# An attention and feed-forward layer on one core: VectorE's masked product and head sum over four units instead of two, in different steps

## The diff under test

`own_pair` and `sum_pair` become `own_units` and `sum_units`, which do four units (128x512 elements) at once. All four rooms of the bank `ps_o` are used. The product stands in the steps with k % 4 == 1, the sum one step later (k % 4 == 2). The four reciprocal pieces of a block move from steps 26, 28, 30, 32 to 27, 28, 31, 32 (after 8m), so that in most of the program a step has one of product, sum and reciprocal. Block 12 keeps its steps, 25 to 28 after 96. The last four units are done as two pairs. `own` grows from 256 to 512 columns, and `s0` moves into a free part of the buffer `xr`. Counts on `own_ready` and `out_summed` follow.

```diff
@@ -140,6 +140,7 @@
         bhl = in_xr(2 * D, F16).rearrange("p (w n) -> p w n", w=2)
         pick = in_xr(P, F16)
         wo_sb = in_xr(D)
+        s0 = xr_flat[:, place[0]:place[0] + COLS // 2].bitcast(BF16)
         wv_by_d = in_xr(D)
         place[0] = 0
         land = in_xr(2 * 4 * 8 * QN).rearrange("p (s x y n) -> p s x y n", s=2, x=8, y=4)
@@ -160,10 +161,9 @@
         shift = sb("shift", [P, 2, CH], F32)
         neghalf = sb("neghalf", [P, 2 * CH], F32)
 
-        s0 = sb("s0", [P, COLS], BF16)
         mx = sb("mx", [P, COLS], BF16)
         mcol = sb("mcol", [P, 2, G], BF16)
-        own = sb("own", [P, 2, D], F32)
+        own = sb("own", [P, 4, D], F32)
 
         obd_flat = own[:, :, :].rearrange("p s n -> p (s n)")
         stats = obd_flat[:, 0:2 * CH * 6].rearrange("p (s t n) -> p s t n", s=2, t=CH)
@@ -900,7 +900,7 @@
 
             def add_high(m):
 
-                pool.wait_ge(out_summed, 4 * (m + 1))
+                pool.wait_ge(out_summed, 2 * (m + 1))
                 pool.wait_ge(land_in[m % 2], 16 * LOADS * (m // 2 + 1))
                 nc.gpsimd.tensor_tensor(block_of_att(m), block_of_att(m), landed(m, 0), ALU.add).then_inc(att_hi_added, 1)
 
@@ -1053,8 +1053,8 @@
                 pe.wait_ge(lo0_ready, n + 1)
                 pe.wait_ge(lo1_ready, n + 1)
 
-                wait(pe, own_ready, n // 2)
-                room = slice(P * (n % 2), P * (n % 2) + P)
+                wait(pe, own_ready, n // 4 + (n >= ALL - 2))
+                room = slice(P * (n % 4), P * (n % 4) + P)
                 for kh in range(KH):
                     for x, low in ((0, 0), (1, 0), (0, 1)):
                         for g in range(G):
@@ -1126,7 +1126,7 @@
                     pe.wait_ge(exp_ready, ALL)
                 if m == 3:
                     pe.wait_ge(mcol_ready, ALL)
-                    pe.wait_ge(own_ready, ALL // 2)
+                    pe.wait_ge(own_ready, ALL // 4 + 1)
                     pe.wait_ge(last_ready, 2)
                 for half in range(2):
                     wait(pe, y_sum_ready, half + 1 if m == 2 else 0)
@@ -1275,23 +1275,24 @@
                 nc.vector.tensor_tensor(probs[:, k // 8, 1, 0, k % 8, :], ps_y[:, :],
                                         probs[:, k // 8, 0, 0, k % 8, :], ALU.subtract).then_inc(lo0_ready, 1)
 
-            def own_pair(qb, k):
-
-                pair = (UNITS * qb + k) // 2
-                dve.wait_ge(pv_ready, 2 * pair + 2)
-                wait(dve, out_summed, pair)
-                nc.vector.tensor_tensor(own[:, :, :].rearrange("p s (q h) -> p (s q) h", h=HH),
-                                        ps_o[:, 0:2 * P].rearrange("p (q h) -> p q h", h=HH),
-                                        hmask[:, :].rearrange("p (o h) -> p o h", o=1).to_broadcast([P, 2 * QN, HH]),
+            def own_units(qb, k, n=4):
+
+                first = (k - n + 1) % 4
+                dve.wait_ge(pv_ready, UNITS * qb + k + 1)
+                wait(dve, out_summed, (UNITS * qb + k) // 4 + first // 2)
+                nc.vector.tensor_tensor(own[:, first:first + n, :].rearrange("p s (q h) -> p (s q) h", h=HH),
+                                        ps_o[:, P * first:P * first + P * n].rearrange("p (q h) -> p q h", h=HH),
+                                        hmask[:, :].rearrange("p (o h) -> p o h", o=1).to_broadcast([P, n * QN, HH]),
                                         ALU.mult).then_inc(own_ready, 1)
 
-            def sum_pair(qb, k):
-
-                dve.wait_ge(own_ready, (UNITS * qb + k) // 2 + 1)
-                if qb == 0 and k == 13:
+            def sum_units(qb, k, n=4):
+
+                first = (k - n + 1) % 4
+                dve.wait_ge(own_ready, (UNITS * qb + k) // 4 + first // 2 + 1)
+                if qb == 0 and k == 15:
                     dve.wait_ge(nat_out[1], 64)
-                nc.vector.tensor_reduce(attT[:, k - 1:k + 1, QN * qb:QN * qb + QN],
-                                        own[:, :, :].rearrange("p s (q h) -> p s q h", h=HH),
+                nc.vector.tensor_reduce(attT[:, k - n + 1:k + 1, QN * qb:QN * qb + QN],
+                                        own[:, first:first + n, :].rearrange("p s (q h) -> p s q h", h=HH),
                                         X_AXIS, ALU.add).then_inc(out_summed, 1)
 
             def denominators(m, piece):
@@ -1327,16 +1328,20 @@
                     elif not last:
                         maximum(qb + 1, 0)
                     for piece in range(4):
-                        m = stage_at(qb, k, (25 + piece, 26 + 2 * piece))
+                        m = stage_at(qb, k, (25 + piece, (27, 28, 31, 32)[piece]))
                         if m is not None:
                             denominators(m, piece)
                     if n == ALL - 2:
                         denominators(BG * NQB - 3, 0)
                     if n == ALL - 1:
                         denominators(BG * NQB - 3, 1)
-                    if k % 2 and unit(qb, k - 2):
-                        own_pair(*unit(qb, k - 2))
-                        sum_pair(*unit(qb, k - 2))
+                    if k % 4 == 1 and unit(qb, k - 2):
+                        own_units(*unit(qb, k - 2))
+                    if k % 4 == 2 and unit(qb, k - 3):
+                        sum_units(*unit(qb, k - 3))
+                    if n == ALL - 1:
+                        own_units(qb, k - 2, 2)
+                        sum_units(qb, k - 2, 2)
             key_low(nc, v, NCH - 1).then_inc(last_key_low, 1)
             v4, v_hi, v_lo = value_parts(v, NCH - 1)
             nc.vector.tensor_copy(v_hi, v4).then_inc(last_value_high, 1)
@@ -1364,7 +1369,7 @@
                 sums = block_of_att(BG * NQB - 1)[:, 4 * half:4 * half + 4]
                 added, spread = (bank[:, P * i:P * i + P].rearrange("p (x s b) -> p x b s", x=4, s=4) for i in range(2))
                 dve.wait_ge(back_ready, half + 1)
-                dve.wait_ge(out_summed, ALL // 2)
+                dve.wait_ge(out_summed, ALL // 4 + 1)
                 nc.vector.tensor_tensor(sums, sums, added, ALU.add).then_inc(last_added, 1)
                 dve.wait_ge(last_added, half + 1)
                 nc.vector.tensor_tensor(sums, sums, spread, ALU.mult).then_inc(last_ready, 1)
@@ -1384,8 +1389,8 @@
             add_rest(0)
             denominators(BG * NQB - 3, 3)
             turn(0)
-            own_pair(NQB - 1, UNITS - 1)
-            sum_pair(NQB - 1, UNITS - 1)
+            own_units(NQB - 1, UNITS - 1, 2)
+            sum_units(NQB - 1, UNITS - 1, 2)
             turn(1)
             finish(0)
             for piece in range(2):
```

## The program it belongs to

```python
xn = _layernorm(x)                                    # x: (16, 256, 128)
q, k, v = (proj(W, b) for ...)                        # (16, 16 heads, 256, 8)
content  = einsum('bhqd,bhkd->bhqk', q, k)
relative = einsum('bhqd,qkd->bhqk', q, rel_k[idx])
w = softmax((content + relative) / sqrt(8))
out = einsum('bhqk,bhkd->bhqd', w, v) + einsum('bhqk,qkd->bhqd', w, rel_v[idx])
x = x + (out @ Wo.T + bo) + ffn(xn)                   # ffn: relu(xn @ Wq1.T + b1) @ Wq2.T + b2, ternary weights
```

## Where the time went without the edit

| | us |
|---|---|
| three runs | 442.29, 440.11, 439.47 (median 440.11) |
| profiled execution, its own time | 441.06 |
| span of the profiled execution | 439.3 |
| granted TensorE clock, mean | 0.997 |
| first reduction to `mcol` (step 0), last one (step 127) | 90.75, 418.39 |

### Profiler output for the unedited kernel

One profiled execution on the slowest core, in us unless ns is written; L12 is line 12 of the kernel. 1 busy time (PEld: TensorE's weight loads), 2 busy tenths in 40 slices (PEclk: granted clock), 3 DMA queues, 4 the chain that ended last, 5 costly groups with the idle time before them and its releaser, 6 DMA issues.

```text
span 439.3 us, 24598 instructions
## 1 busy us (share of the span) xinstructions
PE 394.9 (90%) x10270; PEld 330.5 (75%) x10270; DVE 395.1 (90%) x755; ACT 398.2 (91%) x774; POOL 334.2 (76%) x403
## 2 busy tenths in 40 slices
PE   0778888888999999999999999999999999999975
PEld 0344554577888888888888888888888888888865
DVE  5789886678988899999899999999999999999996
ACT  2889999769999999999999999999999999999930
POOL 7366697646677878887888888888888888888770
PEclk9999999999999999999999999999999999999998
DMA  6625563693312525242424434361524242543597
GB/s 147 211 91 150 93 112 73 164 180 105 68 47 47 94 53 89 60 81 55 87 66 86 85 76 69 78 100 43 97 56 85 61 80 63 89 83 69 106 220 208
DMA packets 154246, 42.01 MB, mean 96 GB/s; under 512 B 118064, under 2 KB 151320, under 8 KB 154008
## 3 DMA queue, kind: packets, MB, share of 16 engines
q1 hardware_dynamic: 147024, 38.35, 42.7%
q10 hardware_dynamic: 7112, 2.10, 2.0%
HBM read 21.02 MB, written 16.27 MB: 85 GB/s over the span
## 4 chain that ended last, share of the span: by engine, by line
DVE 34%; PE 34%; issue 10%; ACT 1%; POOL 1%; DVEq 0%; POOLq 0%; ACTq 0%
DVE mcol L1314 16%; PE ps_s L1160 9%; DVE mx L1271 8%; PE ps_o L1062 7%; PE ps_t L1151 6%; DVE own L1283 5%; PE ps_r L1088 4%; DVE big L1275 3%; PE ps_s L1045 3%; PE ps_s L1040 2%; PE ps_s L1135 1%; POOL big L898 1%; ACT big L1235 0%; DVE attT L1293 0%; ACT s L1191 0%
## 5 line engine op out<-in xcount | busy, mean ns | idle before, releaser
L898 POOL TENSOR_TENSOR big<-p,big 128x512 f16<-128x512 f32 x128 | 148.5, 1160 | 54.0 <-ACT big L1235 50.4
L1045 PE MATMUL ps_s<-by_q_room,e 96*128 96x64 f16 x2048 | 103.1, 192 | 0.5 <-issue 0.5
L1040 PE MATMUL ps_s<-qbd,kst 96*128 96x128 f16 x1024 | 99.0, 218 | 1.7 <-PEq L313 1.2
L1314 DVE TENSOR_REDUCE mcol<-ps_t 128x4 bf16<-128x512 bf16 x128 | 87.9, 687 | 13.2 <-PE ps_t L1151 10.2
L1271 DVE TENSOR_TENSOR mx<-s,ps_s 128x512 bf16<-128x512 bf16 x128 | 86.8, 678 | 0.6 <-ACT s L1191 0.4
L1275 DVE TENSOR_TENSOR big<-ps_y,big 128x512 f16<-128x512 f32 x128 | 87.2, 681 | 0.0
L1045 PEld LDWEIGHTS ps_s<-by_q_room,e 96*128 96x128 f16 x2048 | 85.1, 97 | 0.7 <-issue 0.7
L1160 PE MATMUL ps_s<-negid,mcol 128*128 128x128 bf16 x1024 | 79.4, 220 | 6.7 <-DVE mcol L1314 1.0
L1191 ACT ACTIVATE s<-ps_s 128x512 bf16<-128x512 f32 x128 | 77.5, 606 | 7.9 <-PE ps_s L1045 7.1
L289 POOL COPY by_q_room<-qrel 96x256 uint32<-96x256 uint32 x128 | 78.1, 627 | 6.1 <-DMA qrel<-qr_dram 3.5
L1213 ACT ACTIVATE ps_y<-ps_s 128x512 f32<-128x512 f32 x128 | 75.8, 592 | 2.3 <-DVE big L1275 1.8
(11 more groups left out here) (128 smaller groups left out, 525.9 us busy)
## 6 DMA issues: line engine op xcount, KB each, us to landing
rel_dram<-xr SPq DMA_DIRECT2D x30, 256.0 KB, 3.2
xr<-rel_dram SPq DMA_DIRECT2D x60, 128.0 KB, 3.8
kst<-big SPq DMA_DIRECT2D x48, 64.0 KB, 2.0
qrel<-qr_dram SPq DMA_DIRECT2D x192, 16.0 KB
qbd<-q_dram SPq DMA_DIRECT2D x192, 16.0 KB
y_dram<-big SPq DMA_DIRECT2D x4, 512.0 KB, 3.1
big<-y_dram SPq DMA_DIRECT2D x4, 512.0 KB, 5.9
attT<-relv_dram SPq DMA_DIRECT2D x1, 1536.0 KB, 6.3
```

The costliest lines, as they stand in the source:

```text
L898: nc.gpsimd.tensor_tensor(probs[:, k // 8, 1, 1, k % 8, :], p32[:, k % 2, 1, :], probs[:, k // 8, 0, 1, k % 8, :], ALU.subtract).then_inc( ...
L1040: nc.tensor.matmul(bank[:, P * g:P * g + P], kst[:, g, S * k + P * kh:S * k + P * kh + P], rhs, start=(g == 0), stop=False, skip_group_che ...
L1045: ins = nc.tensor.matmul(bank.rearrange("p (h q j) -> p h q j", q=Q0, j=J)[:, :, q, :], e4[:, first:first + P], rhs.rearrange("p (h j) -> ...
L1314: nc.vector.tensor_reduce(mcol[:, k % 2, :], ps_tb, X_AXIS, ALU.max).then_inc(mcol_ready, 1)
```

## Measured

Run time went down by 1.1%.

The changed kernel takes 435.88 us (median of 4 runs, 434.22 to 437.31). The kernel before has a median of 440.4 us in 4 runs beside it. The ratio is 0.9887, with an interval from 0.9851 to 0.9922: faster by 1.1%, and the medians lie 4.5 us apart. Ratios and intervals leave out runs over 1.5% above the fastest of the same kernel, of which there is one, 438.15 us of e11_share_early. The forecast was 431.0, a gain of 9.1. The sign is right, but the gain is half the size. The time lies in the wide range (426.5 to 436) by 0.12 us, and outside the forecast's own of 429 to 433.

The account below looks back on a forecast made before the run. VectorE was taken to bound steps with a pair, a loop through VectorE and TensorE those with a reciprocal. Saving 9.65 less 0.5, 9.15 us, gave a median of 431.0 us; own range 429 to 433, wide range 426.5 to 436.

Parts of the forecast that it names:

- the forecast 2.40: Steps with a reciprocal: a loop through VectorE and TensorE takes 2.40 us, which holds whatever VectorE leaves out behind `maximum`.
- the product step's 2.47: Step with the wide product: it starts 1.87 us behind `mcol`, then takes 0.60 for itself, 2.47 in all.
- 49.98 of 50 us: ScalarE's busy time in a stretch of the main part, taken as no proof that it is full.
- VectorE's new cost: Wide product and sum on VectorE: 0.68 us and a spacing of 0.60 each; four steps need 9.48 us there.
- Rival C: Slower: wide product and sum spaced over 0.83 us; at 1.0, 10 us more, 450 us; chance 0.05.
- What is late next: ScalarE, five instructions a step: 9.80 us for four steps, the slowest engine, so four steps save 0.33 us.
- the term 9.65: Saving over steps 3 to 119: 29.25 times four steps at 0.33 us each, 9.65 us.
- The stops: Query loads stay on the clock while steps shorten: 0.5 us subtracted for a few blocks with no room left.
- rival D: Query loads decide: some 15 blocks give back up to 0.33 us each, saving 4.7, 435.4 us; chance 0.10.
- The tail: Steps 121 to 127: 16.41 us for six steps before, some 16.3 with the change, costed at nothing.
- Rival B: ScalarE is full now: VectorE's saving becomes waiting, time stays at 440, within 438 to 441; chance 0.10.
- Rival A: ScalarE keeps up; VectorE and TensorE set the pace at 9.67 for four steps: 427.1 us; chance 0.22.

Follow-up runs that it names:

- e11_share_early: Changed kernel with POOL doing half of one ScalarE high part in one step of four, and query loads issued earlier: 433.86 us, ratio 0.9819.
- e2_before_act_light: Kernel before, with ScalarE's second high part cut to 256 of 512 columns from query block 1 on: 442.83 us, ratio 1.0015.
- e1_act_light: Changed kernel with ScalarE's second high part cut to 256 of 512 columns from query block 1 on: 434.72 us, ratio 0.9853.
- e4_same_step: Changed kernel with the wide product and wide sum of four units in one step: 451.77 us, ratio 1.0236.
- e5_recips_unmoved: Changed kernel with the reciprocals left in steps 26, 28, 30, 32: 442.77 us, ratio 1.0017.
- e3_narrow_own: Changed kernel with VectorE's product and sum cut to 16 columns, same places and waits: 436.38 us, ratio 0.9902.
- e12_after_again: The changed kernel with no edit, timed and profiled again beside the third group of runs: 436.87 us, ratio 0.9908.
- e9_share_half: Changed kernel with POOL doing half of one of ScalarE's high parts in one step of four: 434.47 us, ratio 0.9852.
- e10_high_on_pool: Changed kernel with POOL doing the whole second high part of units with k % 4 == 2: 436.16 us, ratio 0.988.

## Afterwards

### Why the prediction was right, and where its size was off

**The bound of the kernel before** was read rightly. VectorE and TensorE set it: e2_before_act_light shows that relief of ScalarE buys nothing there, and e1_act_light shows the forecast 2.40 and the product step's 2.47 (2.48) once ScalarE is out of the way. The argument against trusting 49.98 of 50 us held. That the 2.40 is a loop through both engines was argued and not shown: TensorE shows no idle time in such a step, before or in e1_act_light, where its transposes start at 360.51 and 362.92. So the 2.40 may as well be TensorE's own work, and no run made that lighter. A slip in the working, the product 0.06 later than three spacings of 0.60 where 1.87 - 1.80 is 0.07, changes nothing.

**VectorE's new cost** was right: 0.68 us, spacing 0.60. So was what the order of the work does: one wide instruction a step (e4_same_step, without it, is 10.5 us slower than the kernel before) and the reciprocals moved (e5_recips_unmoved loses the whole gain). Rival C, which needed a spacing over 0.83, was wrong.

**What is late next** was named rightly, ScalarE, and mis-sized. This is the term that failed: "four steps with one move I put at 9.80". It is 9.92. The saving in four steps is 10.14 - 9.93 = 0.21 instead of 0.33, and the term 9.65 becomes 6.2. The error is in how were read. I took the starts, 174.56 and 179.44, 4.88 for ten. But the first of those instructions took 0.62 and the last 0.69: the queue was filling up after a stop, and each start came a little earlier against its end. By ends it is 175.18 to 180.13, 4.95 for ten and 9.90 for four steps, within 0.02 of what the changed kernel does. The changed kernel shows the same where ScalarE catches up behind the stop of step 85:

```profile
311.66 0.59 ACT L1213 ACTIVATE ps_y<-ps_s 128x512 f32<-128x512 f32 x1
...
314.12 0.61 ACT L1213 ACTIVATE ps_y<-ps_s 128x512 f32<-128x512 f32 x1
...
316.58 0.64 ACT L1213 ACTIVATE ps_y<-ps_s 128x512 f32<-128x512 f32 x1
```

One step is 2.46 and 2.46 by starts, and 2.48 and 2.49 by ends.

How ScalarE holds the others was half right. The prediction had `maximum` waiting for its copy. It is `low_part`, which waits for the high part; `maximum` follows it late.

**The stops** were the second term, 0.5 us. In the profiled executions they took 2.3. The late loads of rival D are part of it in that execution: step 85 alone gave 1.0. But they do not recur in every block as D had it (4 waits in one profile of the changed kernel and 1 in the other, not 15), so that D's 435.4 us agree with the measured 435.9 only by chance. What else grew may be general: the five kernels with a pace of 20.27 or more have stops of 1.8 to 4.1 us, mean 2.9; the nine faster ones 2.5 to 8.7, mean 4.8. One reading is that the slack of a slower step absorbs part of a stop of TensorE, which a faster step shows in full. It fits the means and not every row (e3_narrow_own has 3.2 and e11_share_early 2.5, both no more than the kernel before), each row is one execution, and no run tested it. The cause of the pauses stays open. A typical one in the changed kernel, TensorE in step 50:

```profile
219.27 0.32 PE L1045 MATMUL ps_s<-by_q_room,e 96*128 96x64 f16 x5 [0.57 <-issue]
```

The matmul waits for nothing that the profile shows. Steps that are 0.3 us or more over their usual length recur at some places: steps 31 and 88 in seven of the fourteen profiles each, steps 40, 46, 50 and 98 in six each, with few loads too.

**The tail** (steps 121 to 127, costed at nothing) was 16.37 against 16.41, so costing it at nothing was right.

**Rival B** had ScalarE full already. The mechanism was the one that came next, with the wrong price. The Trainium skill, "ScalarE: Activation LUTs", section "What ACT_TABLE_LOAD costs", leads to an estimate of 0.52 us for each such instruction and 2.60 a step; the twenty in a row above take 0.496 each, 2.48 a step. The measurement decides: there was room for 0.21 us in four steps, and the kernel took it.

**Rival A**, 9.67, came true in its pace where ScalarE was relieved (9.70 in e1_act_light), though not in its time: 434.72 us and not 427.1, with 8.7 us of stops.

**The range and the chances.** "Faster" was true by the difference of 4.5 us, just past its bound of 4.4, and not by the bound as it was written, 435.7, since the kernel before came to 440.4 and not 440.11. That 435.88 lies under 436 is luck as well: the range reached that far for the sake of rival D, and the same kernel took 436.87 in e12_after_again. What the pace gave is the forecast's mechanism at two thirds of its price.

### What to carry to other kernels

When three engines are within a few per cent of each other, the one that is second slowest can set the gain of a change, so size that one with the most care. Its rate is read from a stretch in which it is behind, and from the ends of its instructions, not from their starts: here durations grew along such a stretch while the starts ran ahead (4.88 us for ten by starts, 4.95 by ends, 4.96 in the changed kernel). And count step by step, not on average: the same work with two reciprocals in another step lost the whole gain (e5_recips_unmoved), and relief in one step shortened one step (e9_share_half). A long step seen in one profile may be missing in the next of the same kernel (step 85), so profile twice before you explain it.

### What the runs showed of the hardware

- ScalarE's durations hold waiting. The same copy `xr<-ps_s` (`s<-ps_s` before) is 606 ns on average before, 609 in e1_act_light and 648 after, and it is 0.69 in the steps above, while the spacing is 0.49. With the same instruction and shape in all three, the longer mean goes with ScalarE being the slowest, not with a slower instruction.
- A VectorE instruction that waits for and reads what the one in front of it wrote starts 0.72 us behind it, against 0.60 for one that does not (512 columns, e4_same_step and the changed kernel). The Trainium skill, "VectorE: DVE Perf Modes", section "The DRAIN you can't avoid", reports that eight `tensor_copy` took as long with a semaphore after each as with one after the last. This case has other operations, and the wait for the product costs 0.12 us.
- POOL casts 128x256 elements from fp32 to fp16 in 0.40 us (e9_share_half) and 128x512 in 0.61 (e10_high_on_pool).
- The start of the main part (the first `mcol`) ranged from 90.56 to 93.01 us over the fourteen profiles. The kernel before and its two variants, alike up to there, had 90.75, 92.33 and 92.25.
